# A graph network's third edge pass: two f32r message parts for three bf16 parts, and every fifth group of edges picked

### Which function is being tuned?

```python
out = x @ root + bias
x_src = x[src]
for r in range(W.shape[0]):
    mask = (edge_type == r).astype(x.dtype)
    s = segment_sum(x_src * mask[:, None], dst, num_segments=x.shape[0])
    cnt = segment_sum(mask, dst, num_segments=x.shape[0])
    out = out + (s / clip(cnt, 1.0)[:, None]) @ W[r]
```

### Which lines change?

Pass 3 alone. The message is cut into two f32r parts; `low3` and `stk3` are f32r and lie in memory that `ysb` shares (the buffers of the other passes move into it). ScalarE makes one of the four `low3` one-hots of a group and VectorE three; before, VectorE made all four. A turn is five groups, one picked and four gathered; turns alternate the buffer in which they begin.

```diff
-TURN3 = 8
+TURN3 = 5
+LOW3_ACT = 1
...
+            def scatter3(g, b):
+                eng.wait_ge(s_stk[2], g + 1)
+                for u in range(TILE_G):
+                    for part_ in range(2):
+                        for half in range(2):
+                            last = mm(PS[:, ACC + half, 0:LO8], stk3[b][:, part_, u * P:(u + 1) * P],
+                                      low3[b][:, u, half * LO8:(half + 1) * LO8], start=False, stop=True,
+                                      skip_group_check=True)
+                last.then_inc(s_scat[2], 1)
...
-            def turn3(t, ahead):
+            def turn3(t, odd, ahead):
                 for m in range(TURN3):
-                    scatter(2, TURN3 * t + m, m % 2, P, LO4, 2)
+                    scatter3(TURN3 * t + m, (odd + m) % 2)
+                    if ahead and m in (1, 2):
+                        pick_rows(2, t + 1, range(2 * (m - 1), 2 * m))
                     if ahead and m in (3, 4):
-                        pick_rows(2, t + 1, range(2 * (m - 3), 2 * (m - 2)))
-                    if ahead and m in (5, 6):
-                        relate(2, t + 1, range(2 * (m - 5), 2 * (m - 4)))
+                        relate(2, t + 1, range(2 * (m - 3), 2 * (m - 2)))
...
+            def distances3(g):
+                if not first(g, 1):
+                    eng.wait_ge(s_mask[2], g)
+                for u in range(TILE_G):
+                    last = act(dist[:, u * P:(u + 1) * P], k16[:, K_H32:K_H32 + P], ACT.Abs,
+                               bias=d_hi4[:, tile(g, u)], scale=-1.0)
+                for u in range(LOW3_ACT):
+                    last = act(ldist3[:, u, :], k16[:, K_IOTA:K_IOTA + LO4], ACT.Abs, bias=d_lo4[:, tile(g, u)], scale=-1.0)
+                last.then_inc(s_dif[2], 1)
+
+            def casts3(g, b):
+                eng.wait_ge(s_red[2], g + 1)
+                act(part3_t(b, 0), message(2, b), ACT.Copy).then_inc(s_cast0[2], 1)
+                if not first(g):
+                    eng.wait_ge(s_stk[2], g - 1)
+                eng.wait_ge(s_dif[2], g + 1)
+                act(high[b][:, :], dist[:, :], ACT.Relu, bias=1.0, scale=-1.0)
+                if not first(g):
+                    eng.wait_ge(s_scat[2], g)
+                act(low3[b][:, 0:LOW3_ACT, :], ldist3, ACT.Relu, bias=1.0, scale=-1.0).then_inc(s_mask[2], 1)
...
+            def operands3(g, b):
+                eng.wait_ge(s_cast0[2], g + 1)
+                v.tensor_tensor(part3_t(b, 1), message(2, b), part3_t(b, 0, f32), ALU.subtract).then_inc(s_sub[2], 1)
+                if not first(g):
+                    eng.wait_ge(s_scat[2], g)
+                for u in range(LOW3_ACT, TILE_G):
+                    v.tensor_scalar(low3[b][:, u, :], k16[:, K_IOTA:K_IOTA + LO4], d_lo4[:, tile(g, u)], None, ALU.is_equal)
+                eng.wait_ge(s_mask[2], g + 1)
+                eng.wait_ge(s_sub[2], g + 1)
+                for q in range(2):
+                    last = v.tensor_tensor(stk3[b][:, q, :].rearrange("p (t h f) -> p t h f", t=TILE_G, h=4),
+                                           high[b][:, :].rearrange("p (t h f) -> p t h f", t=TILE_G, h=4),
+                                           part3_t(b, q, f32).unsqueeze(2).broadcast_to([P, TILE_G, 4, HID]), ALU.mult)
+                last.then_inc(s_stk[2], 1)
...
-            def turn3(t, ahead):
+            def turn3(t, odd, ahead):
                 g = TURN3 * t
                 if not first(t, 1):
-                    sum_operands(2, g - 1, 1)
-                select_relation(2, t)
+                    operands3(g - 1, 1 - odd)
+                select_relation(2, t, odd)
                 for m in range(1, TURN3):
-                    r, a_turn = (m - 1) % RING, 2 if (m - 1) % RING < TURN3 - 1 - RING else 1
-                    scale_rows(2, g + m, m % 2, r, a_turn * t + (m - 1) // RING + 1)
-                    sum_operands(2, g + m - 1, 1 - m % 2)
+                    scale_rows(2, g + m, (odd + m) % 2, m - 1, t + 1)
+                    operands3(g + m - 1, (odd + m - 1) % 2)
                     if first(t, 1) and m == 1:
                         target_block_onehots()
-                    if ahead and m == 2:
+                    if ahead and m == 1:
                         key_onehots(2, t + 1)
-                    if ahead and m == 6:
+                    if ahead and m == 4:
                         mask_picked(2, t + 1)
```

More of the change, by code:

```diff
@@ L41 @@
 LOW_ACT = (0, 3, 0, 2)
-assert (GROUPS - 2) % RING == 0 and TURN3 * TURNS3 == GROUPS - 2 and TURN3 % TURN == 0
+assert (GROUPS - 2) % RING == 0 and TURN3 * TURNS3 == GROUPS - 2 and TURNS3 <= TURNS
 assert STEPS * 2 * GROUP >= EDGES and NODES < NPAD and PADS <= CH
@@ L90, in gnn_kernel @@
         rw2c = sb("rw2c", [P, NREL * NS])
-        ysb = sb("ysb", [P, C8 * 8 * NREL * HID])
+        with ExitStack() as lent:
+            low = [lent.enter_context(nc.sbuf_tensor(f"low{b}", [P, TILE_G, LO4], bf16)) for b in range(2)]
+            stk = [lent.enter_context(nc.sbuf_tensor(f"stk{b}", [P, 3, TILE_G * P], bf16)) for b in range(2)]
+            ysb = lent.enter_context(nc.sbuf_tensor("ysb", [P, C8 * 8 * NREL * HID], f32))
+        low3, stk3 = [None, None], [None, None]
+        low3[0] = sb("low3_0", [P, TILE_G, LO4], f32r)
+        stk3[0], stk3[1] = (sb(f"stk3_{b}", [P, 2, TILE_G * P], f32r) for b in range(2))
+        low3[1] = sb("low3_1", [P, TILE_G, LO4], f32r)
+        sb("rest_lent", [P, 51456 // 4 - 2 * TILE_G * (LO4 + 2 * P)])
         src_i, dst_i, typ_i = (ysb[:, m * TILES:(m + 1) * TILES].bitcast(i32) for m in range(3))
@@ L113, in gnn_kernel @@
         rows = [sb(f"rows{r}", [P, TILE_G * RT]) for r in range(RING)]
-        low = [sb(f"low{b}", [P, TILE_G, LO4], bf16) for b in range(2)]
         high = [sb(f"high{b}", [P, TILE_G * P], bf16) for b in range(2)]
@@ L117, in gnn_kernel @@
         ldist = sb("ldist", [P, max(LOW_ACT), LO8], bf16)
+        ldist3 = ldist[:, :, :].rearrange("p t n -> p (t n)")[:, 0:LOW3_ACT * LO4].rearrange("p (t n) -> p t n", n=LO4)
         ddist = sb("ddist", [P, TILE_G, LO16], bf16)
@@ L121, in gnn_kernel @@
         dseg = [sb(f"dseg{b}", [P, TILE_G, P], bf16) for b in range(2)]
-        stk = [sb(f"stk{b}", [P, 3, TILE_G * P], bf16) for b in range(2)]
         prod = sb("prod", [P, 2, 2 * NW1])
@@ L130, in gnn_kernel, with part3_t @@
         part = [sb(f"part{b}", [P, 3, TILE_G * HID], bf16) for b in range(2)]
+        part3 = [sb(f"part3_{b}", [P, 2, TILE_G * HID], f32r) for b in range(2)]
+        def part3_t(b, q, dt=f32r):
+            return part3[b][:, q, :].bitcast(dt).rearrange("p (t f) -> p t f", f=HID)
         rest = sb("rest", [P, TILE_G * HID])
@@ L326, in _, with load_keys @@
             eng.wait_ge(s_srow_d, 16 * 8)
-            def load_keys(m, t, rows_, stride):
-                first_at = t * stride * GROUP
+            def load_keys(m, t, rows_):
+                first_at = t * GROUP
                 at = ds(first_at, GROUP) if not isinstance(t, int) else slice(first_at, first_at + GROUP)
@@ L337, in load_keys @@
                 eng.dma_start(hi_r[:, :], srow_d[3 - 2 * m:4 - 2 * m, at].broadcast_to([P, GROUP])).then_inc(s_hir[m], 16)
-            load_keys(0, 0, CH, TURN3 // TURN)
+            load_keys(0, 0, CH)
             yd = y1_d.rearrange("(h c p r) f -> c p h (r f)", h=8, c=C8, p=CH)
@@ L345, in _ @@
             with eng.Fori(1, TURNS3) as i:
-                load_keys(0, i, CH, TURN3 // TURN)
+                load_keys(0, i, CH)
             eng.wait_ge(s_oh[0], TURNS3)
             eng.wait_ge(s_mask_e[0], TURNS3)
-            load_keys(1, 0, KEYS, 1)
+            load_keys(1, 0, KEYS)
             yd = y2_d.rearrange("(h c p r) f -> c p h (r f)", h=4, c=C4, p=CH)
@@ L356, in _ @@
             with eng.Fori(1, TURNS) as i:
-                load_keys(1, i, KEYS, 1)
+                load_keys(1, i, KEYS)
             eng.wait_ge(s_node, NODE_OUT)
@@ L601, in _ @@
             relate(2, 0, range(TILE_G))
[L602 to L605, removed]
+            turn3(0, 0, True)
+            with eng.Fori(0, TURNS3 // 2 - 1) as i:
+                turn3(2 * i + 1, 1, True)
+                turn3(2 * i + 2, 0, True)
+            turn3(TURNS3 - 1, 1, False)
             for g in (GROUPS - 2, GROUPS - 1):
-                scatter(2, g, g % 2, P, LO4, 2)
+                scatter3(g, g % 2)
             eng.wait_ge(s_act, ACT_H)
@@ L814, in _, with step3 @@
             eng.wait_ge(s_dwin, 1)
-            relational(2)
+            def distances3(g):
[17 more added lines that the diff above has]
+                act(low3[b][:, 0:LOW3_ACT, :], ldist3, ACT.Relu, bias=1.0, scale=-1.0).then_inc(s_mask[2], 1)
+            def step3(g, b):
+                if not first(g, 1):
+                    casts3(g - 1, 1 - b)
+                distances3(g)
+            pipelined(eng, step3)
+            casts3(GROUPS - 1, 1)
             eng.wait_ge(s_scat[2], 1 + GROUPS)
@@ L912, in later_arrays @@
```

(19 more changed lines are left out.)

### Where does the old version spend its time?

One profiled execution on the slowest core, in us unless ns is written; L12 is line 12 of the kernel. 1 busy time (PEld: TensorE's weight loads), 2 busy tenths in 40 slices (PEclk: granted clock), 3 DMA queues, 4 the chain that ended last, 5 costly groups with the idle time before them and its releaser, 6 DMA issues.

```text
span 4305.3 us, 89558 instructions
## 1 busy us (share of the span) xinstructions
PE 3742.5 (87%) x22310; PEld 2265.4 (53%) x22310; DVE 3709.9 (86%) x10487; ACT 3220.4 (75%) x8311; POOL 2959.3 (69%) x2940
## 2 busy tenths in 40 slices
PE   7999999999995876777787699999999888888887
PEld 5777777777772333333333355555555444444444
DVE  8999999999998999999999777777777677777776
ACT  7999999999985999999999344444444466666665
POOL 6666666666645777777777477777777576666665
PEclk9999999999997899998989899999999999999999
DMA  3222222222222222222222111111111111111111
GB/s 70 45 45 45 45 44 45 45 44 45 45 46 30 39 40 41 39 40 40 40 40 43 41 19 17 18 17 18 17 18 17 29 20 21 19 21 20 20 21 15
DMA packets 221436, 142.85 MB, mean 33 GB/s; under 512 B 74632, under 2 KB 220622, under 8 KB 221262
## 3 DMA queue, kind: packets, MB, share of 16 engines
q0 software_dynamic: 93824, 38.28, 11.6%
q1 hardware_dynamic: 92096, 77.15, 6.7%
q10 hardware_dynamic: 35470, 26.95, 2.2%
HBM read 109.98 MB, written 32.15 MB: 33 GB/s over the span
## 4 chain that ended last, share of the span: by engine, by line
PE 63%; DVE 14%; POOL 10%; issue 7%; DMA 4%; ACT 2%; DVEq 1%; SPq 0%; ACTq 0%; POOLq 0%
PE PS L427 36%; POOL rows L380 10%; PE PS L634 8%; PE PS L571 7%; PE PS L454 6%; DMA rows<-row_d,ysb 3%; DVE prod L970 3%; DVE stk L954 2%; PE PS L584 2%; PE PS L443 2%; PE PS L432 2%; DVE prod L1154 2%; DVE msg L1158 2%; DVE msg L1086 1%; DVE low L940 1%
## 5 line engine op out<-in xcount | busy, mean ns | idle before, releaser
L427 PE MATMUL PS<-low,stk 128*128 128x392 bf16 (+1 forms) x12120 | 2264.0, 340 | 325.1 <-DVE stk L954 324.1
L427 PEld LDWEIGHTS PS<-low,stk 128*128 128x128 bf16 (+1 forms) x12120 | 1298.0, 114 | 1140.4 <-DVE stk L954 437.9
L380 POOL DMA_INDIRECT rows<-y_d,cidx_i x1316 | 1311.4, 996 | 604.2 <-issue 356.2
L380 POOL DMA_INDIRECT rows<-in_x,ysb x808 | 847.7, 1049 | 408.2 <-DVE prod L970 217.4
L380 POOL DMA_INDIRECT rows<-row_d,ysb x808 | 797.3, 987 | 311.7 <-issue 224.7
L954 DVE TENSOR_TENSOR stk<-high,part 128x512 bf16<-128x512 bf16 (+1 forms) x2424 | 904.7, 414 | 14.3
L970 DVE TENSOR_TENSOR prod<-PS,rows 128x640 f32<-128x640 f32 x808 | 627.4, 818 | 20.4 <-PE PS L454 1.7
L690 ACT ACTIVATE dist<-k,s_hi 128x116 bf16<-128x116 f16 (+1 forms) x1616 | 624.4, 386 | 21.9 <-DVE early L904 15.7
L634 PE MATMUL PS<-low,stk 128*128 128x392 bf16 x2424 | 472.7, 348 | 138.7 <-DVE stk L954 138.7
L715 ACT ACTIVATE high<-dist 128x512 bf16<-128x512 bf16 (+1 forms) x606 | 366.4, 605 | 290.6 <-PE PS L427 290.6
L725 ACT ACTIVATE part<-msg 128x64 bf16<-128x64 f32 (+2 forms) x808 | 221.4, 274 | 471.6 <-DVE msg L1158 367.7
(11 more groups left out here) (175 smaller groups left out, 4526.8 us busy)
## 6 DMA issues: line engine op xcount, KB each, us to landing
hid<-hid_d SPq DMA_DIRECT2D x202, 128.0 KB
attr<-in_attr SPq DMA_DIRECT2D x202, 112.0 KB
rows<-y_d,cidx_i POOLq DMA_INDIRECT x1316, 2.4
rows<-in_x,ysb POOLq DMA_INDIRECT x808
hid_d<-hid_o ACTq DMA_DIRECT2D x202, 64.0 KB
hid_d<-hid_e ACTq DMA_DIRECT2D x202, 64.0 KB
rows<-row_d,ysb POOLq DMA_INDIRECT x808
hi_r<-srow_d SPq DMA_DIRECT2D x75, 128.0 KB, 3.2
```

Of the source, the lines that this page charges most:

```text
L380: eng.indirect_dma_start(rows[r][:, u * (width + room) + room:(u + 1) * (width + room)], None, table, bass.IndirectOffsetOnAxis(idx[:, g * ...
L427: last = mm(PS[0:cols, ACC + half, 0:LO8], stk[b][:, part_, u * cols:(u + 1) * cols], low[b][:, u, half * LO8:(half + 1) * LO8], start=Fal ...
```

### How long did it take before?

| | us |
|---|---|
| median of three runs | 4307.54 (4306.19 to 4308.05) |
| the profiled execution, its own time | 4307.43 |
| its span | 4305.3 |
| TensorE busy, of the span | 3742.5 (87%) |
| VectorE | 3709.9 (86%) |
| ScalarE | 3220.4 (75%) |
| GpSimd | 2959.3 (69%) |
| 2800 to 3000 us, in the third pass: TensorE / VectorE / ScalarE / GpSimd | 190.0 / 150.0 / 94.7 / 143.9 of 200 |
| from 2600 to 3400 us: one gather by GpSimd, of 572 | 1.00 |

### What did the forecast say?

VectorE was to bound the third pass: 21.2 us work, 3.8 us stall and 0.2 us for ScalarE per five groups, 5.04 against 4.79 us a group, 50 us more over 202 groups; forecast 4357 us, range 4285 to 4530.

### What happened to the run time?

Change in run time: +2.8%.

| | before | after |
|---|---|---|
| median, us | 4307.48 | 4425.2 (4424.25 to 4429.05) |
| ratio | | 1.0275, interval 1.0258 to 1.0293 |
| profiled execution, its time / its span, us | 4307.43 / 4305.3 | 4425.1 / 4423.2 |
| third pass, mean from turn to turn, us | 39.38 (eight groups) | 27.59 (five groups) |
| the same a group, us | 4.92 | 5.52 |

The means are taken between the first and the last selection of the pass (2422.7 to 3367.7 us, 24 intervals; 2424.6 to 3500.6 us, 39 intervals). The difference, 0.60 us x 200 groups = 119 us, accounts for the loss of 117.7 us; the pass begins 2 us later. Before, turns of 38.3 us alternate with turns of 40.0; after, all but the first few take 27.3.

A forecast was written before the change was run, and what follows sets the result against it.

The forecast's parts named there:

- a stall of 3.8 us for VectorE: Third pass, turn's end: VectorE waits 2.7 + 0.9 us and some hand-over for the last scatter and relation products, 3.8 us.
- 21.2 us of work a turn: VectorE, third pass: five groups' operands 16.0, scalings 0.8, selection 2.5, keys 1.2 and mask 0.7, together 21.2 us.
- 0.54 us a four-byte one-hot: VectorE's operands, third pass: each one-hot, now four bytes wide, estimated at 0.54 us against 0.34 us for a 2-byte one.
- 0.60 us a product: VectorE's operands, third pass: each of two f32 products estimated at 0.60 us, twice the element time of the 0.34 us ones.
- about 17.6 us per turn of five: TensorE, third pass: 16 matmuls of 24 at bf16 pace, 0.166 us, a scatter 2.7 us, so about 17.6 us a turn.
- the 25.2 that VectorE was to set: Third pass, turn of five: VectorE's work and stall sum to 25.0 us, with 0.2 us added for ScalarE.
- ScalarE runs nearly as full: Third pass: ScalarE, with a 784-column distance and a 4-byte cut, nearly as full as VectorE; 0.2 us added a turn.
- 4.79 us a group: Kernel before, third pass: TensorE sets the pace at 38.3 us per turn of eight, 4.79 us a group.
- f32r matmuls might need two passes: Third pass, TensorE, the far side: f32r matmuls of two passes, or one-hots at half the assumed pace, cost 240 us and more.
- Fewer gathers take nothing off this chain: Third pass, GpSimd: fewer gathers take no time off the VectorE-led chain.

### Why the prediction had the side right and the size wrong

The prediction had 50 us more, 0.25 us a group; measured were 117.7 us (2.7%), 0.60 a group. The main cause is the turn of five groups and the order within it, not the f32r parts. With the parts alone and a turn of eight the kernel took 4316.0 us, 7 us over its base; with the turn of five alone and bf16 parts it took 4626.9 us in a single run, 318 us over; with both, 4425.2. At each end of a turn VectorE, done with the last operands, waits 4.03 us for the last scatter and the relation products behind it; then TensorE stands 6.25 us for the selection and the next operands. That is 10.3 us of a 27.3 us turn in which the two work one after the other. Before, the two waits were 2.58 and 2.00 us in 38.3. When the picks, the mask and the relation products were put one scatter earlier, so that the last scatter ran beside the selection, the kernel took 4333.8 us: 91 of the 118 us were this order. The row picks alone, put earlier, gave 6 us, so most of the 91 came with the mask and the relation products. Of what remained, 25 us, this run does not say which part is whose.

- The prediction named half of this handover, a stall of 3.8 us for VectorE behind the turn's last scatter. Right: 4.03 us.
- It gave VectorE 21.2 us of work a turn, with 0.54 us a four-byte one-hot and 0.60 us a product. Right: 27.30 less waits of 4.03, 1.81 and 0.18 is 21.28 us; a one-hot took 1.74 / 3 = 0.58 us, a product 0.61. The Trainium skill ("VectorE: DVE Perf Modes", the perf-mode tier table) has `tensor_scalar` at 4x in bf16 and 2x in fp32, `tensor_tensor` at 2x and 1x. The trace goes that way: the one-hot went from 0.34 to 0.58 us, the product from 0.34 to 0.61, 1.7 and 1.8 times as long.
- It failed where it gave TensorE "about 17.6 us per turn of five" and so left it out of the sum. TensorE worked 20.86 us a turn. An f32r matmul of 392 columns started every 0.187 us and not every 0.166, which is 1.7 us over 80 of them, and after the stand of 6.25 us the clock was granted at 0.54 for 4 us, another 1.5 us (32 matmuls in 7.51 us for 5.98). Together 20.8. With the 6.25 us stand, in which TensorE can do nothing, and 0.19 ahead of the last scatter that is 27.3 us a turn instead of the 25.2 that VectorE was to set. In VectorE's own sum the same miss is a second wait, 1.81 us for TensorE's row picks ahead of the mask, which the prediction put at nothing.
- Neither size alone carries the miss. With the clock held at 1.00 by matmuls on zeros the kernel took 4431.0 us: the second scatter then waited 1.39 us for VectorE's operands, and the turn, 27.5 us, was 10.7 us led by VectorE and 16.8 led by TensorE. With a third of VectorE's one-hots left out it took 4421.0 us, and with the picks earlier, so that VectorE's second wait went, 4419.4. In these two the time saved went to the clock: 5.4 and 4.7 us of scatters ran at the lower level (granted clock 0.50) where it had been 3.6, and the turn stayed at 27.3 us. So they do not show what VectorE's work costs by itself. That fewer one-hots would pay with the clock held up is argued from these traces and not shown.
- "ScalarE runs nearly as full" was beside the point, and so were the 0.2 us added for it: it worked 18.2 us of 27.3.
- The sum also measured against 4.79 us a group, the shorter of the two turns of the kernel before. Every second turn or so took 40.0 us and not 38.3, with the clock granted at 0.59 over the first 4 us of its scatters, so the mean over the pass was 4.92. After the change it was 5.52. The prediction had no term for the clock.
- The warning that f32r matmuls might need two passes did not come true: at 0.187 us for 392 columns there is room for one at 2.4 GHz (0.163 us), not for two.
- "Fewer gathers take nothing off this chain" was right for the turn of five, where GpSimd worked 17.7 us of 27.3. But in the turn of eight with f32r parts GpSimd was full (501.0 us of gathers and 135.9 us between them in 640) and VectorE waited 93.1 us for gathered rows, and that is why lighter matmuls alone gained nothing there: of the turn of 39.6 us 28 gathers of 1.40 us are 39.2. Shortening the turn relieves GpSimd and pays for it in handovers.

### What carries over to other kernels?

Where work of the next turn is threaded into this one, find the last link that the next turn's start waits for, and keep one big piece of work behind it; moving that link one scatter ahead was worth 91 us here, where leaving out a third of VectorE's one-hots gave 4. A serial handover is a price per turn: a shorter turn pays it more often, so write down what both engines wait at one turn's end before the turn is cut. Sum every engine of a loop, at the pace of its new type and at the clock it gets after a stand, before one is left out. And when less work changes nothing, look at the clock in the new trace before the work is called free: here 1.8 us more at the lower clock hid what a third of the one-hots gave.

### What did the runs show of the hardware?

- An f32r matmul, 128x128 weights and 392 columns, started every 0.187 us at a granted clock of 1.00, against 0.166 us in bf16. Its weight load took 187 to 192 ns (bf16: 95 to 99 ns):

```profile
L604 PEld LDWEIGHTS PS<-low,stk x16: 187/188/192, 3027.8 to 3030.6; 128*128 128x128 f32 x16
```

  The pace equals the load's time and not the columns' (392 / 2.4 GHz = 0.163 us), so the loads probably set it; no run separates them. The Trainium skill ("TensorE: Matmul & The Clock Gate", Weight-path perf modes) says that the fast weight load is off where the type is FP32, and these loads, shown as f32, took twice as long.
- After a stand of 6.25 us the clock was granted at 0.54 over the first 4 us of scatters, and it stayed at 1.00 (2700 to 3340 us) when 26 matmuls on zeros filled the stand. How long the lower level lasted into the work was not the same in each kernel: 3.6 us in the changed one, 4.7 with the picks earlier, and 5.4 with fewer one-hots, after a stand of 5.75 us. The turn came to 27.3 us in all three; that this is more than chance was not tested. After a stand of 2.00 us in the kernel before it was granted at 0.59 over 4 us in some turns and at 1.00 in others.
- A gather of GpSimd took 1.10 us in the mean in the kernels with the f32r operands, with turns of eight (1.096) and of five (1.107), and 1.00 to 1.02 us in those with bf16 ones (0.998 and 1.017). With a third of the f32r one-hots left out it was 1.105 us still. What makes it longer stays open.
